# Pairs moved to layer 1 by SBUF-to-SBUF transfers, and a tile's layers placed behind the next tile's products

### What is the reference?

```python
# 512 samples; dense features and 26 embedding rows of 128 each, all fp32
e = jnp.stack([tbl_f[ids[:, f]] for f in range(26)], axis=1)
combined = jnp.concatenate([dense[:, None, :], e], axis=1)          # 512 x 27 x 128
inter = jnp.einsum('bnd,bmd->bnm', combined, combined)
pairs = inter[:, TRIU_I, TRIU_J]                                     # 351 pairs, i < j
z = jnp.concatenate([dense, pairs, dense], axis=1)                   # 607
h = jnp.maximum(z @ W_top1 + b_top1, 0)                              # 512 wide
h = jnp.maximum(h @ W_top2 + b_top2, 0)                              # 256 wide
y = h @ W_top3
```

### What was edited?

Nine transfers on the sync engine's queue copy a tile's pairs from `gram` to `pairs`, three columns of `gram` at a time, so that the transposes, the copies to `flat` and the copies to `pairs` are gone. The rows of `pairs` are then 126 with three columns each, and `w1_pairs` is ordered and padded with zero rows accordingly on its way in. `gram` and `pairs` are double, and the second half of layer 2 has a PSUM bank of its own. On TensorE a tile's turns and products come first, then all of the layers of the tile before it.

```diff
+JTOPS = list(range(NS - 1, 0, -NC))
+ROW_AT = [sum(JTOPS[:g]) for g in range(len(JTOPS))]
+NRUN = len(JTOPS)
+PC = sum(JTOPS)
+PCS = [PC - JTOPS[-1] if JTOPS[-1] < NC else PC, PC, PC]
+def run_columns(g):
+    return max(1, JTOPS[g] - NC + 1), JTOPS[g] + 1
...
+        def pairs_of(t):
+            return 16 * NRUN * (t // 2 + 1)
...
+            for t in range(NT):
+                sp.wait_ge(picked_v, (t + 1) * NQ)
+                sp.wait_ge(picked_a, (t + 1) * NQ)
+                if t >= 2:
+                    sp.wait_ge(h1_summed, 2 * (t - 1))
+                for g in range(NRUN):
+                    first, end = run_columns(g)
+                    sp.dma_start(pairs[t % 2][ROW_AT[g]:ROW_AT[g] + JTOPS[g], NC - end + first:NC, :],
+                                 gram[t % 2][0:JTOPS[g], first - 1:end - 1, :]).then_inc(pairs_loaded[t % 2], 16)
...
-                pe.wait_ge(pairs_stored, 2 * t + 1)
-                for k in range(K1):
-                    nc.tensor.matmul(h1_sums(k), w1p[:, 0, k * P:(k + 1) * P], pairs[:, 0, :],
-                                     start=False, stop=False, skip_group_check=True)
-                pe.wait_ge(pairs_stored, 2 * t + 2)
+                pe.wait_ge(pairs_loaded[t % 2], pairs_of(t))
                 for half in range(2):
-                    for c in range(1, NC):
+                    for c in range(NC):
                         for k in range(KH * half, KH * half + KH):
-                            last = nc.tensor.matmul(h1_sums(k), w1p[:, c, k * P:(k + 1) * P], pairs[:, c, :],
+                            last = nc.tensor.matmul(h1_sums(k), w1p[0:PCS[c], c, k * P:(k + 1) * P],
+                                                    pairs[t % 2][0:PCS[c], c, :],
                                                     start=False, stop=c == NC - 1, skip_group_check=True)
...
             for t in range(NT + 1):
+                if t < NT:
+                    if t >= 1:
+                        for g in range(NG):
+                            turn_group(t, g)
+                    multiply(t)
                 if t >= 1:
-                    if t < NT:
-                        turn_group(t, 0)
-                    layer_1_dense(t - 1, 0)
-                    flatten(t - 1)
-                    if t < NT:
-                        turn_group(t, 1)
-                    turn_pairs(t - 1, (0,))
-                    turn_pairs(t - 1, (1, 2))
+                    for half in range(2):
+                        layer_1_dense(t - 1, half)
                     layer_1(t - 1)
-                    if t < NT:
-                        turn_group(t, 2)
                     layer_2(t - 1)
-                    if t < NT:
-                        for g in range(3, NG):
-                            turn_group(t, g)
                     layer_3(t - 1)
-                if t < NT:
-                    layer_1_dense(t, 1)
-                if t < NT:
-                    multiply(t)
```

More of the change, by code:

```diff
@@ L19 @@
 NC = 3
-PC = NPAIR // NC
-JA = 20
+JTOPS = list(range(NS - 1, 0, -NC))
[3 more added lines that the diff above has]
+PCS = [PC - JTOPS[-1] if JTOPS[-1] < NC else PC, PC, PC]
 H1, H2 = 512, 256
@@ L50, in first_turns, with pair_row @@
     return range(min(k, NG), min(k + 1, NG) if k < NH - 1 else NG)
-def first_pair(j):
-    return j * (j - 1) // 2
-def pair_rows():
-    ordered = [sorted((SLOTS[i], SLOTS[j])) for j in range(1, NS) for i in range(j)]
-    return [i * NS - i * (i + 1) // 2 + j - i - 1 for i, j in ordered]
+def run_columns(g):
+    return max(1, JTOPS[g] - NC + 1), JTOPS[g] + 1
+def pair_row(i, j):
+    a, b = sorted((SLOTS[i], SLOTS[j]))
+    return a * NS - a * (a + 1) // 2 + b - a - 1
+def pair_rows():
+    rows = [[NPAIR] * NC for _ in range(PC)]
+    for g in range(NRUN):
+        first, end = run_columns(g)
+        for j in range(first, end):
+            for i in range(j):
+                rows[ROW_AT[g] + i][NC - end + j] = pair_row(i, j)
+    return rows
 def dlrm_tower(nc, dense, ids, hot_ids, tables, w1_dense, w1_pairs, b1, w2, b2, w3, out):
@@ L82, in dlrm_tower @@
         cols = sb("cols", [P, B, SP_])
-        gram = sb("gram", [NS, NS - 1, P])
-        flat = sb("flat", [P, NPAIR])
-        pairs = sb("pairs", [PC, NC, P])
+        gram = [sb(f"gram{n}", [NS, NS - 1, P]) for n in range(2)]
+        pairs = [sb(f"pairs{n}", [PC, NC, P]) for n in range(2)]
         w1d = sb("w1d", [P, 2, H1])
@@ L108, in dlrm_tower @@
         gram_ps = [bank("gram_ps0"), bank("gram_ps1")]
-        flat_ps = bank("flat_ps")
         h1_ps = [bank("h1_ps0"), bank("h1_ps1")]
-        h2_ps = bank("h2_ps")
+        h2_ps = [bank("h2_ps0"), bank("h2_ps1")]
         ids_loaded = sem("ids_loaded")
@@ L138, in dlrm_tower @@
         picked_a = sem("picked_a")
[L139 to L143, removed]
+        pairs_loaded = [sem(f"pairs_loaded{n}") for n in range(2)]
         h1_summed = sem("h1_summed")
@@ L155, in dlrm_tower @@
         KH = K1 // 2
-        NA = first_pair(JA)
         def h2_sums(m):
-            return (h2_ps, flat_ps)[m][:, 0:P]
+            return h2_ps[m][:, 0:P]
+        def pairs_of(t):
+            return 16 * NRUN * (t // 2 + 1)
         def loads_of(k):
@@ L170, in pick_blocks @@
                 first = q * GB * SB + s
-                dst = gram[:, :, first:first + SB * (GB - 1) + 1:SB].rearrange("p j k -> p k j")
+                dst = gram[t % 2][:, :, first:first + SB * (GB - 1) + 1:SB].rearrange("p j k -> p k j")
                 last = copy(dst, src)
@@ L203, in _ @@
             sp.dma_start(w1d[:], w1_dense.rearrange("(a p) o -> p a o", p=P)).then_inc(w1d_loaded, 16)
-            sp.dma_start(w1p[:], w1_pairs.rearrange("(c p) o -> p c o", p=PC)).then_inc(weights_loaded, 16)
+            sp.dma_start(w1p[:], w1_pairs.rearrange("(p c) o -> p c o", c=NC)).then_inc(weights_loaded, 16)
             sp.dma_start(w2s[:], w2.rearrange("(k p) o -> p k o", p=P)).then_inc(weights_loaded, 16)
@@ L261, in _, with store_layers @@
             dve.wait_ge(weights_loaded, 5 * 16)
[L262 to L272, removed]
+            def store_layers(t):
                 dve.wait_ge(h1_summed, 2 * t + 2)
@@ L280, in _ @@
                     .then_inc(h2_stored_v, 1)
+            for t in range(NT + 1):
+                if t < NT:
+                    if t >= 2:
+                        dve.wait_ge(pairs_loaded[t % 2], pairs_of(t - 2))
+                    for q in range(NQ):
+                        dve.wait_ge(multiplied, t * NQ + q + 1)
+                        pick_blocks(nc.vector.tensor_copy, t, q, (0, 1)).then_inc(picked_v, 1)
+                if t >= 1:
+                    store_layers(t - 1)
         @block.scalar
@@ L306, in round_table @@
                     nc.scalar.copy(table_hi[:, k % 2, half], table[:, k % NL, half]).then_inc(hi_ready, 1)
-            def store_flat(t):
-                act.wait_ge(flat_turned, 2 * t + 2)
-                nc.scalar.copy(flat[:, NA:NPAIR], h2_ps[:, 0:NPAIR - NA]).then_inc(flat_stored_a, 1)
             def store_h1(t):
@@ L328, in store_y @@
                 act.wait_ge(y_summed, t + 1)
-                nc.scalar.copy(y[0:1, t * P:(t + 1) * P], h2_ps[0:1, P:2 * P]).then_inc(y_stored, 1)
+                nc.scalar.copy(y[0:1, t * P:(t + 1) * P], h2_ps[0][0:1, P:2 * P]).then_inc(y_stored, 1)
             def make_hot(k):
@@ L358, in _ @@
             for t in range(NT + 1):
-                if t >= 1:
-                    if t < NT:
-                        store_group(t, 0)
-                    store_flat(t - 1)
-                    if t < NT:
-                        store_group(t, 1)
-                    store_h1(t - 1)
-                    if t < NT:
-                        store_group(t, 2)
-                    store_h2(t - 1)
-                    if t < NT:
-                        for g in range(3, NG):
+                if t < NT:
+                    if t >= 1:
+                        for g in range(NG):
                             store_group(t, g)
-                    store_y(t - 1)
-                if t < NT:
+                    if t >= 2:
+                        act.wait_ge(pairs_loaded[t % 2], pairs_of(t - 2))
                     for q in range(NQ):
@@ L377, in _ @@
                         pick_blocks(nc.scalar.copy, t, q, (2, 3)).then_inc(picked_a, 1)
+                if t >= 1:
+                    store_h1(t - 1)
+                    store_h2(t - 1)
+                    store_y(t - 1)
         @block.tensor
@@ L430, in multiply @@
                     last.then_inc(multiplied, 1)
[L432 to L453, removed]
             def h1_sums(k):
@@ L504, in layer_3 @@
                     pe.wait_ge((h2_stored_a, h2_stored_v)[k], t + 1)
-                    last = nc.tensor.matmul(h2_ps[0:1, P:2 * P], w3s[:, k:k + 1], h2[:, k, :],
+                    last = nc.tensor.matmul(h2_ps[0][0:1, P:2 * P], w3s[:, k:k + 1], h2[:, k, :],
                                             start=k == 0, stop=k == K2 - 1)
@@ L553 @@
```

(4 more changed lines are left out.)

### Where does the old version spend its time?

How to read it: one execution, slowest core, us unless ns; L and a number is a source line. 1 busy time by engine, 2 the same in 40 slices (tenths; PEclk the granted TensorE clock), 3 DMA queues, 4 the chain that set the end, 5 groups by cost and what they waited for, 6 DMA issues and landing times.

```text
span 129.3 us, 2083 instructions
## 1 busy us (share of the span) xinstructions
PE 112.4 (87%) x772; PEld 98.2 (76%) x772; DVE 63.3 (49%) x148; ACT 65.7 (51%) x140; POOL 79.7 (62%) x83
## 2 busy tenths in 40 slices
PE   0049894998839999999999999999999999999994
PEld 0036673886637869988989888989998998898991
DVE  5266668969948605753114763114672120764211
ACT  3132319969939535772344782254773043773011
POOL 2877877988888777877778777787777830000000
PEclk9999999999986999999999999999998699999599
DMA  3799996897999721212212122121211210000000
GB/s 81 156 258 238 221 226 159 240 219 143 218 282 253 191 60 42 61 42 65 61 41 61 46 61 57 44 61 41 66 49 57 61 41 0 0 0 5 0 0 1
DMA packets 7335, 12.62 MB, mean 98 GB/s; under 512 B 2582, under 2 KB 3606, under 8 KB 7326
## 3 DMA queue, kind: packets, MB, share of 16 engines
q1 hardware_dynamic: 4894, 7.51, 25.2%
q0 software_dynamic: 2432, 4.99, 15.3%
HBM read 12.49 MB, written 0.00 MB: 97 GB/s over the span
## 4 chain that ended last, share of the span: by engine, by line
PE 68%; POOL 16%; DMA 8%; issue 5%; DVE 1%; ACT 0%
PE gram_ps L428 24%; POOL rows L223 16%; PE h_ps L397 7%; PE turn_ps L412 6%; DMA rows<-tbl,index 6%; PE h_ps L484 6%; PE h_ps L469 6%; PE h_ps L478 5%; PE flat_ps L441 4%; PE h_ps L497 3%; PE flat_ps L497 3%; DMA index<-ids 2%; PE h_ps L505 2%; PE h_ps L441 1%; PE h_ps L452 1%
## 5 line engine op out<-in xcount | busy, mean ns | idle before, releaser
L223 POOL DMA_INDIRECT rows<-tbl,index x76 | 78.9, 1038 | 24.4 <-issue 22.9
L172 DVE COPY gram<-gram_ps 27x104 f32<-27x104 f32 x64 | 23.8, 372 | 21.7 <-PE gram_ps L428 19.5
L397 PE MATMUL h_ps<-hot,table_hi 125*128 125x512 f32 x56 | 24.1, 456 | 11.3 <-DVE hot L253 9.0
L428 PE MATMUL gram_ps<-cols 128*128 128x104 f32 x256 | 32.1, 277 | 0.8 <-issue 0.3
L428 PEld LDWEIGHTS gram_ps<-cols 128*128 128x128 f32 x256 | 30.4, 192 | 2.9 <-DVE gram L172 1.8
L172 ACT COPY gram<-gram_ps 27x104 f32<-27x104 f32 x64 | 24.2, 378 | 13.5 <-PE gram_ps L428 11.4
L397 PEld LDWEIGHTS h_ps<-hot,table_hi 125*128 125x128 f32 x56 | 12.0, 214 | 15.0 <-issue 9.3
L253 DVE TENSOR_SCALAR hot<-hot_id,row_no 125x512 fp32r<-125x512 int32 x49 | 20.6, 483 | 3.9 <-DMA hot_id<-hot_ids 3.7
L397 PE MATMUL h_ps<-hot,table_lo 125*128 125x512 f32 x56 | 22.4, 424 | 0.0
L306 ACT CAST table_hi<-table 125x512 fp32r<-125x512 f32 x14 | 8.1, 618 | 16.7 <-DMA table<-tbl 16.7
L412 PE MATMUL turn_ps<-ident,rows 128*128 128x128 f32 x80 | 12.1, 280 | 2.4 <-DMA rows<-tbl,index 2.4
(11 more groups left out here) (37 smaller groups left out, 78.2 us busy)
## 6 DMA issues: line engine op xcount, KB each, us to landing
table<-tbl SPq DMA_DIRECT2D x6, 448.0 KB
hot_id<-hot_ids SPq DMA_DIRECT2D x7, 256.0 KB, 5.2
rows<-tbl,index POOLq DMA_INDIRECT x76, 2.5
w1p<-w_pairs SPq DMA_DIRECT2D x1, 702.0 KB
w1d<-w_dense SPq DMA_DIRECT2D x1, 512.0 KB, 8.2
w2s<-w SPq DMA_DIRECT2D x1, 512.0 KB
table<-tbl SPq DMA_DIRECT2D x2, 224.0 KB
table<-tbl SPq DMA_DIRECT2D x6, 52.0 KB
```

The source lines that it names most:

```text
L172: last = copy(dst, src)
L223: pool.indirect_dma_start(rows[:, t, n + 1, :], None, tables[f], bass.IndirectOffsetOnAxis(index[:, t, f:f + 1], 0)) \
L397: last = nc.tensor.matmul(h1_ps[k % 2][:], (table_hi, table_lo)[part][:, k % 2, c * D:(c + 1) * D], hot[:, c, :], start=n == 0, stop=n == ...
L428: last = nc.tensor.matmul(gram_ps[m % 2][:, k * SB * (NS - 1):(k + 1) * SB * (NS - 1)], cols[:, b:b + SB, :], cols[:, b:b + SB, 1:NS], sta ...
```

### How fast was the old version?

| | |
|---|---|
| time, median of 3 runs | 133.53 us (132.62 to 136.5) |
| span of the profiled execution | 129.3 us |
| busy, share of the span | PE 87%, GpSimd 62%, ScalarE 51%, VectorE 49% |
| chain that ended last | PE 68%, GpSimd 16%, DMA 8% |
| TensorE busy, 50 to 60, 60 to 70, 70 to 80, 80 to 90 us | 10.00, 9.74, 9.82, 9.78 us |
| granted clock, 100 to 104, 116 to 120 and 120 to 124 us | 0.66, 0.97, 0.60 (1.00 in the stretches from 50 to 90 us) |
| gathers in 10 us from 50 us on | 8 |
| a gather from issue to landing, median | 2.5 us |
| products of the four tiles begin (chain) | 48.27, 68.24, 87.95, 109.02 us |

### What was predicted before the run?

TensorE and GpSimd's gathers (1.25 us each) were taken to set the pace. A tail 4.0 us longer, less 1.1 for the earlier start, gives 2.9; with 1 to 2 for the clock, about 4.2 longer: 137.7 us, range 135.0 to 141.0.

### What happened to the run time?

The edit cost 2.9% of the run time.

| | before | after |
|---|---|---|
| time, median of 4 runs | 133.94 us (132.62 to 136.5) | 137.81 us (136.91 to 139.29) |
| ratio | | 1.0293, 95% interval 1.0188 to 1.0399 |
| span of the profiled execution | 129.3 us | 137.5 us |

The kernel became slower by about 3.9 us; the interval of the ratio lies wholly above 1, its lower end just under 1.02. Single times overlap: over all runs of this case the kernel before took 129.0 to 138.2 us (33 runs) and the kernel after 134.3 to 139.3 us (8 runs). The two profiled executions are 8.2 us apart, and that of the kernel after belongs to its slowest run (139.29 us), so one of them, or both, is not typical; a second profile of each is among the experiments.

What follows compares the result with a forecast made beforehand.

Steps and rivals of the forecast that it cites:

- The second set of layers makes the tail 4.0 us longer, 14.4 us in all.: Behind tile 3's products: two sets of layers, 7.1 to 7.3 us each, 14.4 us against the old tail's 10.4.
- The terms that the prediction lists for a set: One tile's layers: dense 2 x 0.87, 24 matmul instructions at 1.79 per 16, 4 x 0.45, layer 3 about 0.8 us.
- The nine transfers hide behind tile 2's layers.: After tile 3's products: its nine transfers run beside tile 2's layers, with no time of their own in the sum.
- The old order had caught up with the gathers exactly, so no saving ahead of that point can bring the end forward, and the last products start only 1.1 us earlier.: At the last gather, landed about 106.5 us, turned 106.40: earlier savings become waiting; tile 3's products start about 1.1 us earlier.
- TensorE idles some 5 us ahead of the last products, and the fallen clock costs 1 to 2 us.: Ahead of tile 3's products: TensorE idles some 5 us, and a low-clock stretch adds 1 to 2 us.
- The forecast of 4.2 us: Whole kernel: about 4.2 us longer than before, expected at 137.7 us; chance of slower 0.78.

### Why the prediction held for the time, and where its steps missed

The main cause of the slowdown is shown: with the transfers, layer 1 of a tile starts about 9 us after the tile's products, because nine transfers are issued one after the other (6.71 us) and the last has still to land. To cover that, the change puts another tile's layers behind the products, and on the last tile this means two sets of layers, 14.6 us from the products to the last matmul, where the old kernel had 10.6 to 10.9 us with its transposes. With eight of the nine transfers left out the tail stayed at 14.6 us; with tile 2's layers left out the kernel did not get faster (138.8 us, beside 137.51 us for the kernel after); with both left out it took 131.83 us, 0.9867 of the kernel before (0.9792 to 0.9941). So it is the two together: the route is long, and the order that hides it makes the tail as long. With the order alone changed and the transposes kept the kernel took 145.41 us, against 134.81 us for the kernel before beside it.

Point by point:

- *The second set of layers makes the tail 4.0 us longer, 14.4 us in all.* Right: 14.6 us, 3.7 to 4.0 more. The terms that the prediction lists for a set add up to 7.0 us, though, and not to the 7.1 to 7.3 that it went on with; measured were 7.2 and 7.4 us.
- *The nine transfers hide behind tile 2's layers.* Right, but with 0.2 us to spare: layer 1 of tile 3 starts 9.02 us after the dense part with tile 2's layers in place, and 8.83 us after it, held by the transfers, without them.
- *The old order had caught up with the gathers exactly, so no saving ahead of that point can bring the end forward, and the last products start only 1.1 us earlier.* This is the step that failed. It was read off one execution, a quick one, in which TensorE had finished the first look-ups early, and even there no wait for a gather is recorded: from 60 us on TensorE waited 0.4 us in all in either profile of the old kernel, and never for a gather. In a second execution, at 133.54 us near the median, the last gather started at the same time within 0.2 us, but TensorE was behind: the last products started 7.30 us after the start of the last gather and not 4.89. The new kernel has 3.86 to 4.27 us. So the transposes taken away did buy something, about 3.0 us in an execution near the median: it was TensorE that set the end of the old kernel, close behind the gathers in one execution and about 2.4 us further behind in the other, while the new kernel waits for the gathers.
- *TensorE idles some 5 us ahead of the last products, and the fallen clock costs 1 to 2 us.* The direction was right, the size too small. The waits for the last gathers were 1.93 and 4.32 us, with 0.7 us more ahead of the products, and the products took 10.8 and 10.4 us where the old kernel took 8.0: 2.4 to 2.8 us. With the wait filled by extra transposes they took 8.1 us at a clock of 1.00 in the one execution profiled. Page "TensorE: Matmul & The Clock Gate" of the Trainium skill, section "Part 1: The HAM clock gate (the "warmup" mystery)", says that an idle TensorE falls to 1.2 GHz and that activity brings 2.4 GHz back. The trace agrees for this wait, with a granted clock of 0.50 from 106 to 114 us, at the end of the 4.32 us wait and behind it, and of 0.93 in the next 4 us.

Taken over the two profiles that lie near their medians (133.54 and 138.13 us), the last matmul ends 4.2 us later, and the parts are: last gather 1.1 later, start of the products behind it 3.0 earlier, products 2.4 longer, tail 3.7 longer. The forecast of 4.2 us came close to the measured 3.9 partly by luck: the larger saving was offset by the larger loss to the clock and by the later gather, for which the forecast had no term. That last 1.1 us is open: last gathers started between 102.6 and 106.1 us in the profiles of all variants, and the kernel with the order alone changed, without any transfer, had 105.0. The difference arises before the first transfer at 60.65 us, since from then on the gathers run at the same pace everywhere (44.9 us for the last 36); whether the changed kernel shifts it or only chance does was not tried.

### What carries over to other kernels?

Replacing on-engine work by a transfer is paid for in latency at the place where nothing is left to overlap, so price the last tile by itself: the transposes added some 3.4 us to the last tile's tail (10.6 to 10.9 us, less some 7.3 us for a set of layers), and with no other tile's layers to cover them the nine transfers held TensorE up for 6.9 us. Small transfers issued in a row on one queue add up by their issue (0.7 us each here, 6.71 us for nine of 2 to 39 KB). Page "DMA: Bandwidth & Descriptors" of the Trainium skill, section "Rules for kernel authors", advises to coalesce many small ones since under 64 KB one pays mostly overhead. The trace agrees in that the issue of the smallest transfer, 2 KB, took 0.64 us and that of the largest, 39 KB, 0.83 us, in the run with tile 2's layers left out. Before concluding from one profile that two engines keep exactly equal pace, look whether one of them is recorded waiting for the other, and look at a second execution: here it moved the start of the last products, counted from the last gather's start, by 2.4 us.

### What did the runs show of the hardware that was not expected?

- A wait of TensorE shows up as a longer stretch of work behind it, though not in proportion. The same 64 matmul instructions ahead of the tail took, by the wait ahead of the last turns: 8.1 us with none (the wait wholly filled), with 0.38 us (the order alone changed) and with 0.65 us (tile 2's layers left out; this one was for ScalarE's copies), 9.4 us with 0.98 us (one transfer of nine), 9.2 us with 2.61 us (the wait filled in part), 9.9 us with 3.19 us (one transfer, and tile 2's layers left out), 10.8 us with 1.93 us and 10.4 us with 4.32 us (the kernel after). In all but the two with filling some 0.7 us more of waiting stood just ahead of the products.
- The clock also fell where TensorE was never recorded idle for long. In the second profile of the kernel before it was 1.00 from 118 to 122 us, with the 26 small transposes, and 0.59 in the next 4 us; TensorE is shown busy for 3.98 and 3.99 of 4 us. What brought the clock down there was not tried:

```profile
118.00:122.00 4.00, 3.98 (x42) 3.48 (x40) 1.84 (x5) 1.63 (x5) 0.00 (x0) 1.00 0.02 4
122.00:126.00 4.00, 3.99 (x19) 3.71 (x20) 0.72 (x2) 0.17 (x1) 0.00 (x0) 0.59 0.00 0
```

- One issue of an SBUF-to-SBUF transfer on the sync engine's queue took 0.61 to 0.91 us (median 0.71, 36 of them), with sizes from 2 to 39 KB: nine in a row took 0.83, 0.61, 0.75, 0.62, 0.79, 0.75, 0.66, 0.71 and 0.64 us, from the largest to the smallest.
